# Steps of a hyperbolic pair moved into every second slot, both units together, in an attention kernel on one core

## The chip, the cores and the metric

One program on one core of one Trainium2 chip. The metric is the device time of one execution in microseconds (us). The engines are named as in the profile: PE (TensorE), DVE (VectorE), ACT (ScalarE), POOL (GpSimd), SP (SyncE, which here only issues DMAs).

## The reference

Input x is 4 x 2048 x 256 in float32. It is normalised, projected to 16 heads of 16 dimensions, and rotated. Three kinds of causal attention follow, then a projection, a normalisation and a soft mixture of 16 experts:

```python
outs.append(_sdpa(q[:, :N1], k[:, :N1], v[:, :N1], 1.0 / math.sqrt(HD)))          # 6 heads
outs.append(_hyp_attn(q[:, N1:N1 + N2], k[:, N1:N1 + N2], v[:, N1:N1 + N2], curvature))  # 4 heads
outs.append(_sdpa(qn, kn, v[:, N1 + N2:], math.sqrt(HD)))                          # 6 heads

# inside _hyp_attn, for every pair of query and key
arg = jnp.maximum(-curv * inner, 1.0 + 1e-07)
dis = jnp.sqrt(1.0 / curv) * jnp.arccosh(arg)
scores = 1.0 / (eps + dis) + causal_bias
```

So a plain head needs one exponential for each score. A hyperbolic head needs a square, a root, two logarithms, an exponential for the inverse, a subtraction of the row's maximum and a last exponential.

## The kernel before

Three blocks follow one another: the projection (`block_project`), the attention (`block_attend`), and the output projection with the experts (`block_experts`). Only the attention is touched by the change.

**Units and slots.** The attention works on units of 512 queries by 128 keys for a group of four heads. There are 40 units for each of four groups and four batches; three groups are plain and one is hyperbolic. At the causal diagonal (16 of each 40 units) a unit has a mask and keeps 512, 384, 256 or 128 of its queries, four units of each width. The program is laid out in 960 slots. Each slot has one plain exponential on ACT over two of the four heads (`exp_plain`, L1298), so a plain unit takes two slots. The two halves use two PSUM buffers in turn: `scores(s + 1)` (L1172, and L1175 for a diagonal unit's mask) waits until the exponential of slot s - 1 has freed its buffer.

**The pair.** Two hyperbolic units make a pair, 80 pairs in all. The steps of a pair on ACT are the root of both units (L1306, with a table load before it at L1302 and behind it at L1307), the distance of each unit (L1313), the logarithm for each half of the heads (L1319), the inverse of each unit (L1325), and the last exponential of each unit, called values (L1330). `STEPS_AT` gives the offset of each step from the pair's root in slots, and `PERIOD` the 12 slots between two roots. `hyp_passes` turns both into a list of steps for each slot, stretched slightly so that the last one ends in the last slot. In a slot ACT first does the plain exponential and then the steps.

**The other engines.** PE works in slots too: in slot s it does `scores(s + 1)`, the first half of the slot's side tasks, in an even slot the plain product with V of the unit before (L1195), the other side tasks, and the hyperbolic products of values two slots back. Side tasks are score matmuls whose result DVE takes from one of two side banks: "chunk" (L1213 on PE, L1491 on DVE) for row maxima, "take" (L1227, L1503) for the hyperbolic arguments, "rows" (L1236, L1508), "turn" and "untranspose". `side_plan` deals them out to slots by the time ACT is planned to spend in each slot, from the constants `ACT_US`, `ACT_COL` and `TABLE_US`; the eight takes of a pair stand at fixed slots, two in each of the slots 6 to 3 ahead of its root. POOL goes through each pair in a fixed order: the sum behind the root for the previous pair's two units (L1370; DVE does the other heads' at L1464), four squares of the new pair (L1365), and four subtractions for the previous pair (L1380, with the mask at L1385 on the diagonal). Values of a unit wait for its two subtractions, distance of a unit for its sum.

Of the kernel before, what the change touches and what calls it, by code (L numbers as in the profile page):

```python
# [58 lines left out]

NPAIR = NK // 2  # L60
PERIOD = 12
STEPS_AT = {"root": 0, "dist0": 4, "dist1": 5, "log0": 6, "log1": 7, "inverse0": 9, "inverse1": 10,
            "values0": 14, "values1": 15}

PACE = {"k": 2, "q": 1}

# [43 lines left out]
def hyp_passes():  # L110

    order = sorted((PERIOD * m + off, what, m) for m in range(NPAIR) for what, off in STEPS_AT.items())
    last = order[-1][0]
# [2151 lines left out]
```

## Time and profile before

| | |
|---|---|
| three timed runs | 3434.36, 3440.86, 3449.63 us, median 3440.86 |
| the profiled execution | 3441.52 us, of which 3439.7 us is the span from the first instruction to the last |
| busy share of the span | PE 77%, DVE 70%, ACT 82%, POOL 59% |
| mean granted TensorE clock | 0.858 of full speed |

The busy shares are means over three blocks with different limits. The slices of the page and a window over the attention alone tell them apart. A wait is given as the idle time of an engine just before an instruction, with what ended it.

### The profile page before, as it was taken

Reading aid. Unit: us, or ns where it says so; the run is one execution under the profiler, and the core shown is the slowest. Engines: PE = TensorE matmul, PEld = TensorE weight load, DVE = VectorE, ACT = ScalarE, POOL = GpSimd, SP = SyncE. Lnnn points to the kernel's source line nnn. Section 1 sums busy time; section 2 is a strip of 40 time slices with the busy share of each in tenths; the row PEclk is TensorE's granted clock in tenths of the full one; section 3 lists DMA queues with packets and bytes.
Section 4 is the critical chain, followed back from the end, with each engine's and each line's share of the span. In section 5 each row is a group of like instructions: output and inputs, shape, how many; then the busy total and the mean of one; then the engine's idle time right before and its main releaser. Section 6 shows DMA issues by size and latency. Waiting matters only on the chain. (4 is left out here: it accounts for less than half of the span.)

```text
span 3439.7 us, 42670 instructions
## 1 busy us (share of the span) xinstructions
PE 2660.2 (77%) x14988; PEld 1119.6 (33%) x14988; DVE 2417.3 (70%) x4343; ACT 2805.4 (82%) x3164; POOL 2041.5 (59%) x1434
## 2 busy tenths in 40 slices
PE   6777688787887777877877887887887864868776
PEld 3454422222222222222222222222222213757655
DVE  6988677778876767777677777766777725575562
ACT  4665589999999999999999999999999993342441
POOL 4655456767767677776777767766877762021121
PEclk9888799889888989989999888888899876877876
DMA  2364720212005020300502121040100005010100
GB/s 86 110 152 129 169 66 3 55 30 53 14 2 102 5 53 18 66 15 2 101 6 53 25 54 20 2 98 9 34 14 16 4 2 139 25 49 25 50 25 25
DMA packets 143268, 163.85 MB, mean 48 GB/s; under 512 B 49616, under 2 KB 119120, under 8 KB 141008
## 3 DMA queue, kind: packets, MB, share of 16 engines
q1 hardware_dynamic: 143056, 161.13, 20.4%
q8 instruction: 120, 1.97, 0.2%
q14 instruction: 92, 0.75, 0.1%
HBM read 108.53 MB, written 52.56 MB: 47 GB/s over the span
## 5 line engine op out<-in xcount | busy, mean ns | idle before, releaser
L1491 DVE TENSOR_REDUCE b_mxp<-b_side 128x1 f32<-128x512 f32 (+3 forms) x1600 | 908.6, 606 | 392.0 <-PE b_side L1213 239.2
L1365 POOL TENSOR_TENSOR b_EH<-b_A 128x1024 f32<-128x1024 f32 (+3 forms) x320 | 521.3, 1639 | 674.7 <-DVE b_A L1503 674.3
L1298 ACT ACTIVATE b_E<-b_score 128x1024 f32<-128x1024 f32 x960 | 842.7, 902 | 59.8 <-PE b_score L1175 34.2
L1380 POOL TENSOR_TENSOR b_A<-b_A,b_M 128x1024 f32<-128x1024 f32 (+3 forms) x320 | 672.6, 2120 | 15.9 <-ACT b_A L1325 15.9
L1195 PE MATMUL b_out<-b_E,b_V 128*17 128x512 f32 (+3 forms) x3840 | 526.1, 623 | 1.2 <-ACT b_E L1298 1.2
L1503 DVE TENSOR_SCALAR b_A<-b_side 128x512 f32<-128x512 f32 (+1 forms) x640 | 382.7, 632 | 160.6 <-PE b_side L1227 157.4
L1370 POOL TENSOR_TENSOR b_A<-b_A,b_EH 128x1024 f32<-128x1024 f32 (+3 forms) x160 | 389.9, 2457 | 3.1 <-ACT b_EH L1306 3.1
L1464 DVE TENSOR_TENSOR b_A<-b_A,b_EH 128x1024 f32<-128x1024 f32 (+3 forms) x160 | 341.3, 2170 | 21.9 <-ACT b_EH L1306 21.8
L1319 ACT ACTIVATE b_A<-b_A,k_eps_dis,k_root 128x1024 f32<-128x1024 f32 (+1 forms) x320 | 352.9, 1163 | 0.0
L1172 PE MATMUL b_score<-k_QS,k_KS 102*128 102x512 bf16 (+3 forms) x800 | 249.5, 387 | 95.0 <-ACT b_E L1298 83.6
L1313 ACT ACTIVATE b_A<-b_A 128x2048 f32<-128x2048 f32 (+3 forms) x160 | 266.2, 1664 | 11.6 <-POOL b_A L1370 11.4
L1330 ACT ACTIVATE b_A<-b_A 128x2048 f32<-128x2048 f32 (+3 forms) x160 | 265.0, 1656 | 9.1 <-POOL b_A L1385 6.2
L1306 ACT ACTIVATE b_EH<-b_EH,k_m_one 128x2048 f32<-128x2048 f32 (+3 forms) x160 | 270.7, 1739 | 1.0
L1325 ACT ACTIVATE b_A<-b_A 128x2048 f32<-128x2048 f32 (+3 forms) x160 | 267.0, 1670 | 0.0
L1213 PE MATMUL b_side<-b_KS,b_QS 102*128 102x512 bf16 (+3 forms) x568 | 204.3, 385 | 78.0 <-DVE b_mxp L1491 52.8
L1703 POOL TENSOR_TENSOR c_XN<-c_XN,c_beta 128x256 f32<-128x256 f32 x64 | 57.6, 930 | 342.1 <-DVE c_XN L1784 342.1
L1213 PE MATMUL b_side<-b_KS,k_QS 102*128 102x512 bf16 (+2 forms) x472 | 170.0, 390 | 57.1 <-DVE b_mxp L1491 46.0
L1172 PE MATMUL b_score<-b_QS,b_KS 102*128 102x512 bf16 (+1 forms) x480 | 155.4, 400 | 63.8 <-ACT b_E L1298 63.3
L1213 PE MATMUL b_side<-k_KS,k_QS 102*128 102x512 bf16 (+3 forms) x424 | 153.9, 389 | 65.0 <-DVE b_mxp L1491 51.5
L1172 PE MATMUL b_score<-k_QS,b_KS 102*128 102x512 bf16 (+1 forms) x480 | 147.8, 382 | 41.6 <-ACT b_E L1298 41.0
L505 POOL TENSOR_TENSOR a_QK<-a_T 128x256 f32<-128x256 f32 x64 | 83.4, 1303 | 147.0 <-DVE a_T L581 146.9
L1175 PE MATMUL b_score<-k_identb,k_neg_lowb 128*128 128x128 bf16 x768 | 165.9, 234 | 0.0
(231 smaller groups left out, 4662.6 us busy)
## 6 DMA issues: line engine op xcount, KB each, us to landing
parts<-a_TS SPq DMA_DIRECT2D x32, 768.0 KB
k_QS<-parts SPq DMA_DIRECT2D x132, 128.0 KB
b_M<-m_dram SPq DMA_DIRECT2D x16, 1024.0 KB, 5.2
v_dram<-a_V SPq DMA_DIRECT2D x16, 544.0 KB, 3.0
b_V<-v_dram SPq DMA_DIRECT2D x16, 544.0 KB, 5.1
a_X<-x SPq DMA_DIRECT2D x16, 512.0 KB, 7.1
y_dram<-b_YT SPq DMA_DIRECT2D x64, 128.0 KB, 2.0
c_Y<-y_dram SPq DMA_DIRECT2D x16, 512.0 KB, 6.6
```

What stands on the lines that cost most here:

```text
L1172: ins = t.matmul(score[half][:, x, c0:QT], KS[k_at[b, g]][0:KROWS, h, kb * P:(kb + 1) * P], stack[0:KROWS, h, q + c0:q + QT], start=True, ...
L1195: ins = t.matmul(obank[hyp][32 * h:32 * h + PW, c0:QT], V[:, v_at[b, g], kb, PW * h:PW * h + PW], probs[:, h, c0:QT], start=(kb == 0), sto ...
L1213: ins = t.matmul(out[:, 0:wide], stack[0:KROWS, h, q + j * P:q + (j + 1) * P], KS[k_at[b, g]][0:KROWS, h, c * QT:c * QT + wide], start=Tru ...
L1298: a.activation(E[:, n % 2, 2 * half:2 * half + 2, c0:QT], score[half][:, :, c0:QT], ACT.Exp).then_inc(e_ready, 1)
L1306: a.activation(x, x, ACT.Sqrt, bias=k["m_one"][:, :]).then_inc(root_done, 1)
L1319: ins = a.activation(x, x, ACT.Ln, bias=k["eps_dis"][:, :], scale=k["root"][:, h:h + 1])
L1365: g_.tensor_tensor(hyp_tile(EH, n, half), x, x, ALU.mult).then_inc(sq_done, 1)
L1370: g_.tensor_tensor(x, x, hyp_tile(EH, n, 1), ALU.add).then_inc(sum_pool, 1)
L1380: ins = g_.tensor_tensor(x, x, M[:, hh, c0:QT], ALU.subtract)
L1464: v.tensor_tensor(x, x, hyp_tile(EH, n, 0), ALU.add).then_inc(sum_dve, 1)
L1491: v.tensor_reduce(mxp[:, j * G + h, c:c + 1], src[:, 0:wide], AX_X, ALU.min if g == HYP_G else ALU.max).then_inc(side_free, 1)
L1503: v.tensor_scalar(A[:, u // 2 % 2, u % 2, h, c0:QT], src[:, c0:QT], ARG_MIN, None, ALU.max).then_inc(side_free, 1)
```

## The change

The offsets of the steps in `STEPS_AT` are changed and nothing else. The root stays at 0. The distances of both units go to slot 4 (from 4 and 5), both logarithms to 6 (from 6 and 7), both inverses to 8 (from 9 and 10), and both values to 14 (from 14 and 15), that is slot 2 of the next period.

```diff
 NPAIR = NK // 2
 PERIOD = 12
-STEPS_AT = {"root": 0, "dist0": 4, "dist1": 5, "log0": 6, "log1": 7, "inverse0": 9, "inverse1": 10,
-            "values0": 14, "values1": 15}
+
+STEPS_AT = {"root": 0, "dist0": 4, "dist1": 4, "log0": 6, "log1": 6, "inverse0": 8, "inverse1": 8,
+            "values0": 14, "values1": 14}
```

Counted from a root, steps stood in slots 0, 2, 3, 4, 5, 6, 7, 9 and 10 of the 12, and stand now in 0, 2, 4, 6 and 8. With the stretch, 37 of the 80 roots of the changed kernel lie in even slots and 43 in odd ones.

The first place is ACT's program from slot 300 to the start of the root of pair 25 in slot 304. Before:

```order
L1298 ACTIVATE b_E<-b_score0 128x1024
L1298 ACTIVATE b_E<-b_score1 128x1024
L1325 ACTIVATE b_A<-b_A 128x2048
L1298 ACTIVATE b_E<-b_score0 128x1024
L1325 ACTIVATE b_A<-b_A 128x4x384
L1298 ACTIVATE b_E<-b_score1 128x1024
L1298 ACTIVATE b_E<-b_score0 128x1024
L1302 ACT_TABLE_LOAD
L1306 ACTIVATE b_EH<-b_EH,k_m_one 128x4x256
```

After, the same slots (lines are one higher in the changed kernel):

```order
L1299 ACTIVATE b_E<-b_score0 128x1024
L1326 ACTIVATE b_A<-b_A 128x2048
L1326 ACTIVATE b_A<-b_A 128x4x384
L1299 ACTIVATE b_E<-b_score1 128x1024
L1299 ACTIVATE b_E<-b_score0 128x1024
L1299 ACTIVATE b_E<-b_score1 128x1024
L1299 ACTIVATE b_E<-b_score0 128x1024
L1303 ACT_TABLE_LOAD
L1307 ACTIVATE b_EH<-b_EH,k_m_one 128x4x256
```

The two inverses have moved together and ahead, and four plain exponentials now stand in a row before the table load, where two did.

The second place is ACT behind that root, slots 305 to 308, with the values of the pair before and the distances of this one. Before:

```order
L1298 ACTIVATE b_E<-b_score1 128x1024
L1298 ACTIVATE b_E<-b_score0 128x1024
L1330 ACTIVATE b_A<-b_A 128x2048
L1298 ACTIVATE b_E<-b_score1 128x1024
L1330 ACTIVATE b_A<-b_A 128x4x384
L1298 ACTIVATE b_E<-b_score0 128x1024
L1313 ACTIVATE b_A<-b_A 128x4x256
L1298 ACTIVATE b_E<-b_score1 128x1024
L1313 ACTIVATE b_A<-b_A 128x4x128
```

After:

```order
L1299 ACTIVATE b_E<-b_score1 128x1024
L1299 ACTIVATE b_E<-b_score0 128x1024
L1331 ACTIVATE b_A<-b_A 128x2048
L1331 ACTIVATE b_A<-b_A 128x4x384
L1299 ACTIVATE b_E<-b_score1 128x1024
L1299 ACTIVATE b_E<-b_score0 128x1024
L1314 ACTIVATE b_A<-b_A 128x4x256
L1314 ACTIVATE b_A<-b_A 128x4x128
```

The second values instruction has moved ahead of one exponential, and so has the second distance.

The third place is PE in slots 301 to 303, the same stretch as the first place. `b_score0` are the scores of even slots, `b_score1` those of odd ones, so the first row is the scores of slot 302. Before, down to the scores of slot 304:

```order
L1172 MATMUL b_score0<-k_QS1,k_KS1 128x512 x2
L1227 MATMUL b_side1<-b_QS2,b_KS2 128x256
L1227 MATMUL b_side0<-b_QS2,b_KS2 128x256
L1172 MATMUL b_score1<-k_QS1,k_KS1 128x512 x2
L1236 MATMUL b_side1<-k_identb,b_mparts 3x128 x8
L1213 MATMUL b_side0<-b_KS3,b_QS2 128x256
L1218 MATMUL b_side0<-k_identb,k_neg_upb 128x128
L1195 MATMUL b_out0<-b_E,b_V 17x512 x4
L1213 MATMUL b_side1<-b_KS3,b_QS2 128x512
L1213 MATMUL b_side0<-b_KS3,b_QS2 128x512
L1172 MATMUL b_score0<-k_QS1,k_KS1 128x512 x2
```

After, down to the scores of slot 305:

```order
L1173 MATMUL b_score0<-k_QS1,k_KS1 128x512 x2
L1228 MATMUL b_side1<-b_QS2,b_KS2 128x256
L1228 MATMUL b_side0<-b_QS2,b_KS2 128x256
L1173 MATMUL b_score1<-k_QS1,k_KS1 128x512 x2
L1237 MATMUL b_side1<-k_identb,b_mparts 3x128 x8
L1196 MATMUL b_out0<-b_E,b_V 17x512 x4
L1173 MATMUL b_score0<-k_QS1,k_KS1 128x512 x2
L1173 MATMUL b_score1<-k_QS1,k_KS1 128x512 x2
```

Between the scores of slot 303 (the first `b_score1`) and those of slot 304 there stood a task of rows, three chunks (one with its mask) and the product with V; now the rows and the product with V alone. Slot 303 itself has no task any more: the scores of slot 305 follow at once.

## Rows read from the trace of the kernel before

**Rows 1.** The page: busy time by engine, and ACT's busy tenths in 40 slices.
```profile
PE 2660.2 (77%) x14988; PEld 1119.6 (33%) x14988; DVE 2417.3 (70%) x4343; ACT 2805.4 (82%) x3164; POOL 2041.5 (59%) x1434
...
ACT  4665589999999999999999999999999993342441
```

**Rows 2.** The attention as one window, busy us of each engine, granted clock.
```profile
core 0: us, PE busy (x) PEld busy (x) DVE busy (x) ACT busy (x) POOL busy (x), PEclk, DMA share, GB/s
425.00:2860.00 2435.00, 1945.49 (x11309) 577.90 (x11302) 1753.32 (x2755) 2339.80 (x2158) 1717.53 (x1059) 0.88 0.17 34
```

**Rows 3.** ACT's waits in 430:2850: total us, times, longest us.
```profile
ACT b_E L1298 <- PE b_score L1172: 22.9, 30, 3.0
ACT b_E L1298 <- PE b_score L1175: 22.4, 25, 1.8
ACT b_A L1313 <- POOL b_A L1370: 11.4, 18, 1.3
...
ACT b_A L1330 <- POOL b_A L1385: 6.2, 9, 1.6
...
ACT b_A L1330 <- POOL b_A L1380: 2.4, 5, 0.8
```

**Rows 4.** ACT in order of time about one root: start us, us, instruction.
```profile
1522.41 1.01 ACT L1298 ACTIVATE b_E<-b_score 128x1024 f32<-128x1024 f32 x1
1523.81 1.02 ACT L1298 ACTIVATE b_E<-b_score 128x1024 f32<-128x1024 f32 x1 [0.40 <-PE b_score L1172]
1524.73 1.90 ACT L1325 ACTIVATE b_A<-b_A 128x2048 f32<-128x2048 f32 x1
1526.53 1.02 ACT L1298 ACTIVATE b_E<-b_score 128x1024 f32<-128x1024 f32 x1
...
1529.23 1.94 ACT L1298 ACTIVATE b_E<-b_score 128x1024 f32<-128x1024 f32 x2
...
1532.49 3.90 ACT L1306 ACTIVATE b_EH<-b_EH,k_m_one 128x2048 f32<-128x2048 f32 x2
```

**Rows 5.** PE in order of time, the same stretch.
```profile
1523.18 0.59 PE L1172 MATMUL b_score<-b_QS,k_KS 102*128 102x512 bf16 x2
1523.61 0.38 PE L1227 MATMUL b_side<-k_QS,b_KS 102*128 102x512 bf16 x1
1523.92 1.05 PE L1195 MATMUL b_out<-b_E,b_V 128*17 128x512 f32 x8
1524.90 0.39 PE L1227 MATMUL b_side<-k_QS,b_KS 102*128 102x512 bf16 x1
1525.13 0.59 PE L1172 MATMUL b_score<-b_QS,k_KS 102*128 102x512 bf16 x2
...
1530.31 0.60 PE L1172 MATMUL b_score<-b_QS,k_KS 102*128 102x512 bf16 x2 [0.65 <-ACT b_E L1298]
```

**Rows 6.** ACT ahead of another root, in order of time.
```profile
801.99 1.02 ACT L1298 ACTIVATE b_E<-b_score 128x1024 f32<-128x1024 f32 x1 [1.43 <-PE b_score L1172]
803.57 1.02 ACT L1298 ACTIVATE b_E<-b_score 128x1024 f32<-128x1024 f32 x1 [0.56 <-PE b_score L1172]
```

**Rows 7.** PE in the same stretch.
```profile
800.80 0.61 PE L1236 MATMUL b_side<-k_identb,b_mparts 128*3 128x128 bf16 x8 [1.34 <-DVE b_A L1503]
801.34 0.61 PE L1172 MATMUL b_score<-k_QS,b_KS 102*128 102x512 bf16 x2
801.88 1.05 PE L1195 MATMUL b_out<-b_E,b_V 128*17 128x512 f32 x8
802.87 0.60 PE L1172 MATMUL b_score<-k_QS,b_KS 102*128 102x512 bf16 x2
```

**Rows 8.** ACT at a diagonal unit, and the values behind that root.
```profile
1561.23 0.93 ACT L1298 ACTIVATE b_E<-b_score 128x512 f32<-128x512 f32 x2
...
1571.66 1.03 ACT L1298 ACTIVATE b_E<-b_score 128x1024 f32<-128x1024 f32 x1
1572.67 1.91 ACT L1330 ACTIVATE b_A<-b_A 128x2048 f32<-128x2048 f32 x1
```

**Rows 9.** POOL in that stretch.
```profile
1562.38 10.26 POOL L1380 TENSOR_TENSOR b_A<-b_A,b_M 128x1024 f32<-128x1024 f32 x4
1572.60 5.66 POOL L1370 TENSOR_TENSOR b_A<-b_A,b_EH 128x1024 f32<-128x1024 f32 x2
```

**Rows 10.** DVE with two side tasks.
```profile
1527.18 1.28 DVE L1491 TENSOR_REDUCE b_mxp<-b_side 128x1 f32<-128x512 f32 x2
```

## The prediction

> **What bounds the kernel now.** I read the page's busy line first: ACT has 82% of the span, more than any other engine [rows 1]. That is a mean over three blocks, so its slices come next: from the eighth to the thirty-third ACT is at 9 tenths or more, and about half busy outside [rows 1]. That stretch is the attention. Taken as one window it is 2435 us, of which ACT is busy 2339.8, PE 1945.5, DVE 1753.3 and POOL 1717.5 [rows 2]. So ACT sets the pace of the attention, and only 95 us of it are idle. The list of waits says where these are: 22.9 + 22.4 us ahead of plain exponentials, for scores (55 waits), 11.4 us ahead of distances (18 waits) and 6.2 + 2.4 us ahead of values (14 waits), for POOL [rows 3]. The rest is the fill at the block's start and gaps of some tens of ns.
>
> The change leaves every instruction of ACT as it is and only moves some. Outside the attention nothing changes. So the time can move only through ACT's waits: at best they go, which is worth 45.3 + 11.4 + 8.6 = 65 us; there is no such floor on the other side. The question is which new waits the order makes.
>
> **The move itself on ACT.** Neighbours on ACT overlap. An exponential of 1.02 us is followed by an inverse 0.92 us after its start, an inverse of 1.90 us by an exponential 1.80 us after, and two exponentials in a row take 1.94 us, 1.02 + 0.92 [rows 4]. So each instruction costs about 0.10 us less than its duration, whichever kind stands next to it, and 320 new neighbourhoods of step and step cost nothing and bring nothing. I take 0.
>
> The Trainium skill, page "ScalarE: Activation LUTs", section "What ACT_TABLE_LOAD costs", says that back-to-back ACTIVATEs overlap by about 93 ns. Read as a gain of putting like steps next to each other, that would be 320 x 0.093 = 30 us off, an estimate from the page. The rows above show the same overlap for mixed neighbours already, so it is no gain here.
>
> **Four exponentials in a row before each root (term A).** Before, the slots ahead of a root went exponential, inverse, exponential, inverse, exponential, exponential. Now both inverses come first and four exponentials follow. The scores of a slot may start only when the exponential two slots earlier has ended. Before, at least one step of 1.8 us and an exponential lay between that release and the need. In the row of four, the third and fourth have only one exponential of 0.92 us for cover.
>
> What PE needs for it: the score matmuls start 0.06 us after the exponential's end (1529.23 + 1.02 to 1530.31), take 0.59 us, and the waiting exponential starts 0.04 us later (1523.18 + 0.59 to 1523.81) [rows 4, 5]. That is 0.69 us, under 0.92: scores alone are hidden when the unit is wide. But PE works in order. In an even slot the product with V stands between two scores: 0.43 us from scores to what follows, 0.98 us from the product with V to what follows [rows 5]. If the root is in an even slot, this product stands exactly between the scores of the third and of the fourth exponential. Then 0.06 + 0.43 + 0.98 + 0.59 + 0.04 = 2.10 us on PE face two exponentials, 1.84 us: 0.26 us are lost for each such run. The same order can be seen in the trace before: rows, scores, product with V, scores ahead of an exponential that stood behind another, and there it waited 0.56 us, the one ahead of it 1.43 us [rows 6, 7]. On the diagonal the exponentials shrink (two of half width take 0.93 us [rows 8]) while PE's part, with its mask matmul, shrinks less: 0.06 + 0.3 + 0.5 + 0.5 + 0.04, about 1.4 us by halving what scales with width, plus up to 0.2 for masks, against 0.93, so some 0.6 to 0.8 us are lost. 12 of 40 units are narrow, and 4 more are wide with a mask.
>
> 37 roots lie in even slots: 0.6 x 0.26 + 0.1 x 0.46 + 0.3 x 0.8 = 0.44, and 37 x 0.44 = 16 us. For the 43 in odd slots only narrow units lose, about 0.7 us of PE's scores against 0.45 of exponential, for two exponentials, so 0.3 x 0.5 x 43 = 6 us. Some 60 side tasks remain in the slot just ahead of the roots, which the planner puts there; 60 x 0.05 = 3 us more. Together 25 us. Bounds: 37 x 0.26 = 10 us if narrow units lose nothing; 37 x (1.43 + 0.56) = 74 us if every even run is like the worst row.
>
> **Second values and second distance come one exponential earlier (term B).** Values of the second unit wait for POOL's fourth subtraction. POOL's chain is anchored on the takes, which DVE does in the slots 6 to 3 ahead of the root, so it doesn't come earlier with the values: squares, then four subtractions in 10.26 us, then two sums in 5.66 [rows 9]. In this pair the last subtraction ends at 1572.64 and the values start at 1572.67 behind an exponential that began at 1571.66 [rows 8, 9]: no wait is listed, and no room is left. With the values ahead of that exponential, ACT waits about 0.9 us. The same holds for the second distance. 14 values and 18 distances wait already [rows 3], so they have no room: (14 + 18) x 0.92 = 29 us at most. A wait at the values gives the distances room, and ACT's delay from term A gives the values room, about 0.4 us a pair, so I take half, 15 us. Lower bound 0, where POOL's chain starts earlier because the inverses, which the subtractions need too, come one to two slots earlier. Behind these instructions stand the exponential of the slot and then all of ACT, so such a wait is paid in full.
>
> **Side tasks pile up in slots with steps (term C).** The planner gives a slot tasks by ACT's time in it. Slots with two steps get more: outside the root's slots 117 hold five or more tasks (before 25) and 54 hold six or more (before 3), counted from the plan. The scores two slots on are queued behind them. Their cover is an exponential, two steps and an exponential: 2 x 0.92 + 2 x 1.80 = 5.44 us. DVE takes 0.64 us for a task [rows 10]; six tasks, scores and what surrounds them are 3.84 + 0.59 + 0.43 + 0.10 = 4.96 us, and the product with V partly lies under DVE's time. So six tasks just fit and a seventh, or a late start, doesn't. I charge the 54 slots with 0.25 us, 13 us, and take off 8 us for waits of before that lose their cause, above all those of the exponential that stood directly behind another after the logarithms, like the 0.40 us at 1523.81 [rows 4]. Net +5 us. Bounds: -45 us if all score waits of before go [rows 3]; +43 us if each of the 54 loses 0.8 us, the mean of the 55 score waits.
>
> **The rest.** SP issues the same DMAs. The 16 loads of row maxima into M come up to two slots earlier in SP's order and wait there for the subtractions of the pair before, which end some slots later; key and query loads queued behind them are placed 14 or more slots ahead of their use, so this costs nothing unless that lead is gone. The last values of the program move by one slot at narrow units, under 1 us.
>
> **Sum.** 25 + 15 + 5 = +45 us. The profiled execution took 3441.5 us, 0.7 us above the median of the timed runs. 3441.5 + 45 = 3487 us, 1.3% slower.
>
> **Rivals.**
> - *The cover holds (0 +- 17 us).* PE's 0.69 us is below 0.92 us in the wide units, the 0.26 us of the even runs is little, and a delay in one place gives room in the next. Then A and B are under 10 us each and waits saved elsewhere pay for them: 3441 us. Against it are the 0.56 us of [rows 6] and the pair with no room in [rows 8, 9]. Chance 0.18.
> - *Longer cover removes waits (faster).* The place is the scores behind a step slot. Before, one step and one exponential, 2.7 us, covered the scores of the exponential that stood behind another; now two steps do. If PE is early throughout, so that it has the scores of the third and fourth exponential ready within 0.92 us, the 45 us of score waits shrink to a third: 3441.5 - 30 = 3411 us. It decides if PE's work between two exponentials of the run stays below 1.84 us. For it: PE is idle 20% of the window [rows 2]. Against: the release rule holds PE back in the run however early it is. Chance 0.14.
> - *The piles win (much slower).* 54 slots at 0.8 us and A at its upper half: 43 + 50 + 15 = +108, 3550 us. For it: before, score waits reached 3.0 us [rows 3]. Against: the window of a step slot still fits six tasks. Chance 0.11.
> - *PE's clock falls.* PE would work in bursts with rests between them in the long step slots and starve in the rows of exponentials. The granted clock of the window is 0.88, so some stretches are at 1.2 GHz already [rows 2]. If every run of four met the lower level, its two scores would take about 0.4 us more each than the cover allows: 80 x 0.8 = 64 us, with B 79, 3520 us. The Trainium skill, "TensorE: Matmul & The Clock Gate", section "Why this matters for your kernels", warns of idle gaps between bursts of matmuls; that is this rival. Against it is that PE's total work and idle time are unchanged. Chance 0.07.
> - The change can't fail to do what it says: the order of the instructions is fixed by the program.
>
> **How the numbers follow.** My forecast has 0.50 and its own range is 3460 to 3515. The predicted time is its centre, 3487 us. The sum of the lower bounds lies at 3441.5 + 10 + 0 - 45 = 3406, that of the upper at 3441.5 + 74 + 29 + 43 = 3588; both ends need all terms to miss together. With the rivals the range is 3432 to 3540, which leaves out most of the faster case and half of the heavy one. A change under 0.5%, 17 us, can hardly be told from none here. Slower by more than that: nearly all of my forecast (0.48), 0.11 and 0.07, 0.66. Within: 0.18 and a little of my forecast, 0.20. Faster: 0.14.
>
> **What would show it.** Right: ACT's busy time in the attention is unchanged to a few us and its window longer by about the loss. Waits ahead of exponentials grow from 45 to about 75 us, and the growth stands at the third and fourth exponential ahead of a table load. Waits ahead of values grow from 8.6 to about 20 us. Neighbouring steps overlap by 0.10 us. Wrong: score waits that stay or shrink, waits ahead of values that stay (B), waits mainly behind step slots with six or more tasks (C too small), a granted clock below 0.85 in the attention, or longer ACT instructions.

## The result, and the profile after

The changed kernel takes 3691.1 us (median, 3683.9 to 3693.4), the kernel before 3442.1 us on the same chip: ratio 1.072, 95% interval 1.069 to 1.075. That is 249 us, where 45 were forecast. The sign was right, the size was wrong by a factor of five, and the time lies far outside the forecast range of 3432 to 3540 us.

The page after, busy line and ACT's slices:

```profile
PE 2764.6 (75%) x14988; PEld 1144.5 (31%) x14988; DVE 2436.8 (66%) x4343; ACT 2821.6 (76%) x3164; POOL 2042.2 (55%) x1434
...
ACT  5656588889898888888888888989988896434441
```

The attention as one window (its end is now near 3100 us), with the same columns as [rows 2]:

```profile
425.00:3110.00 2685.00, 2048.70 (x11304) 602.21 (x11297) 1771.68 (x2754) 2355.83 (x2156) 1720.25 (x1059) 0.84 0.15 30
```

Against [rows 2] the window is 250 us longer, with the same instructions. ACT is busy 16 us longer, its idle time grew from 95 to 329 us, and the granted clock fell from 0.88 to 0.84. From the first plain exponential to the last it is 2428.0 us before and 2679.9 after, 252 us more, which is the whole change of the span. So nothing of note happened outside the attention.

ACT's waits in it, to be read against [rows 3] (lines are one higher):

```profile
ACT b_E L1299 <- PE b_score L1173: 139.6, 92, 6.2
ACT b_E L1299 <- PE b_score L1176: 93.3, 65, 4.8
ACT b_A L1331 <- POOL b_A L1381: 27.0, 20, 2.8
ACT b_A L1331 <- POOL b_A L1386: 22.2, 17, 3.2
ACT b_A L1314 <- POOL b_A L1371: 16.0, 37, 1.0
```

Waits ahead of plain exponentials went from 45.3 to 232.9 us, ahead of values from 8.6 to 49.2, ahead of distances from 11.4 to 16.0. The 16 us of longer busy time are the overlaps of about 0.10 us that some 145 more waits break (257 against 112 over 0.06 us).

The profile's rows don't say in which slot an exponential stands, but the order does: the n-th row of that line is slot n. So I summed ACT's idle time over 0.06 us ahead of each plain exponential by its distance from the last root. In the tables "root+6" is the exponential six slots behind a root, "run" the three slots ahead of a root and the root's own, and "all" the waits ahead of plain exponentials, values and distances together (some 15 us of it are the fill at the block's start). All values are us, from one profiled execution each:

| kernel | root+3, +4 | root+6 | root+8 | run | values | distances | all |
|---|---|---|---|---|---|---|---|
| before | 1.4 | 16.4 | 0.0 | 17.1 | 9.1 | 11.6 | 79.3 |
| after | 5.7 | 149.5 | 0.5 | 61.1 | 49.4 | 16.9 | 312.1 |

The sum of the waits grew by 233 us; with the 16 us of lost overlap that is the 249 us. And 133 us of it stand at one place: the exponential six slots behind a root, two slots behind the distances. The forecast had looked for the loss in the run.

That place in order of time, about the pair of the order rows above. ACT first:

```profile
1286.40 1.93 ACT L1299 ACTIVATE b_E<-b_score 128x1024 f32<-128x1024 f32 x2
1288.21 1.59 ACT L1314 ACTIVATE b_A<-b_A 128x1024 f32<-128x1024 f32 x2
1289.67 1.04 ACT L1299 ACTIVATE b_E<-b_score 128x1024 f32<-128x1024 f32 x1
...
1294.69 1.02 ACT L1299 ACTIVATE b_E<-b_score 128x1024 f32<-128x1024 f32 x1 [3.53 <-PE b_score L1173]
```

PE in the same stretch:

```profile
1287.48 0.61 PE L1173 MATMUL b_score<-k_QS,k_KS 102*128 102x512 bf16 x2 [0.93 <-ACT b_E L1299]
1287.92 0.43 PE L1214 MATMUL b_side<-b_KS,k_QS 102*128 102x512 bf16 x2
...
1289.35 1.91 PE L1196 MATMUL b_out<-b_E,b_V 128*17 128x512 f32 x8
1291.19 1.03 PE L1214 MATMUL b_side<-b_KS,k_QS 102*128 102x512 bf16 x2
1292.16 1.90 PE L1196 MATMUL b_out<-b_A,b_V 128*17 128x512 f32 x16
1293.99 0.60 PE L1173 MATMUL b_score<-k_QS,k_KS 102*128 102x512 bf16 x2
```

PE's block of the distances' slot starts at 1287.48 with scores, when an exponential has freed the buffer. Then come five chunks, the plain product with V, and both hyperbolic products (x16). Only at 1293.99 follow the scores for which ACT waits. That is 6.5 us of PE in order, and ACT had 3.7 us of work to cover it (1287.42, the end of the first exponential, to 1291.16; the last 0.5 us of it are two short steps for the row maxima). The plain product takes 1.91 us here where it took 1.05 in [rows 5], and the two chunks behind it 1.03 us where the same two matmuls take 0.6: PE is at the lower of its two clock levels for these. That is 1.3 of the 3.53 us that ACT waits. The hyperbolic products behind them are at the upper level again.

**How long the block is over all pairs.** The same can be read for every pair: PE's block from the first score matmul behind the release to the last matmul of the scores for root+6, and ACT's cover from the release to the point where it could have started. What PE does at the lower level is read from its rows and the granted clock at their time. Means of 78 pairs (the first and the last are left out), us:

| kernel | start behind the release | length of the block | PE busy in it at the lower level | cover | wait at root+6 |
|---|---|---|---|---|---|
| before | 0.95 | 4.42 | 1.56 | 6.49 | 0.21 |
| after | 0.55 | 6.45 | 3.63 | 5.44 | 1.90 |

The cover shrank by 1.05 us and the block grew by 2.03. About half of that growth is the lower clock: by the ratio of 1.05 to 1.91 us for one product, 3.63 us at the lower level are 1.6 us longer than at the upper, against 0.7 before (an estimate). And 143 of the 148.5 us of these waits stand at the 63 pairs whose block ran partly at the lower level; at the other 15 the wait is 0.37 us each. The lower level was there before too, in 36 blocks, but behind a longer cover.

Two slots on, in the block of slot 6, lie as many tasks (4.8 on average, 4.5 in slot 4), and root+8 waits 0.5 us in all. That block has no hyperbolic product, it is 3.6 us long, ran at the lower level in one pair of 78, and the four logarithms give it 8.0 us of cover.

### The profile page after: what moved, and what is told of

Read it like the earlier page. It is cut to its first block and busy times, and to the rows that moved or that the text cites. A ratio compares the mean times of both kernels' runs of the same rounds, so it can differ in the third digit from the quotient of the medians.

```text
span 3691.6 us, 42671 instructions
## 1 busy us (share of the span) xinstructions
PE 2764.6 (75%) x14988; PEld 1144.5 (31%) x14988; DVE 2436.8 (66%) x4343; ACT 2821.6 (76%) x3164; POOL 2042.2 (55%) x1434
## 5 line engine op out<-in xcount | busy, mean ns | idle before, releaser
L1299 ACT ACTIVATE b_E<-b_score 128x1024 f32<-128x1024 f32 x960 | 816.5, 890 | 247.0 <-PE b_score L1173 139.6
L1381 POOL TENSOR_TENSOR b_A<-b_A,b_M 128x1024 f32<-128x1024 f32 (+3 forms) x320 | 700.0, 2206 | 11.5 <-ACT b_A L1326 11.5
L1196 PE MATMUL b_out<-b_E,b_V 128*17 128x512 f32 (+3 forms) x3840 | 544.9, 641 | 0.0
L1371 POOL TENSOR_TENSOR b_A<-b_A,b_EH 128x1024 f32<-128x1024 f32 (+3 forms) x160 | 365.3, 2302 | 3.1 <-ACT b_EH L1307 3.1
L1465 DVE TENSOR_TENSOR b_A<-b_A,b_EH 128x1024 f32<-128x1024 f32 (+3 forms) x160 | 350.0, 2224 | 20.4 <-ACT b_EH L1307 20.1
L1320 ACT ACTIVATE b_A<-b_A,k_eps_dis,k_root 128x1024 f32<-128x1024 f32 (+1 forms) x320 | 342.6, 1144 | 0.0
L1331 ACT ACTIVATE b_A<-b_A 128x2048 f32<-128x2048 f32 (+3 forms) x160 | 260.4, 1655 | 49.4 <-POOL b_A L1381 27.0
L1214 PE MATMUL b_side<-b_KS,b_QS 102*128 102x512 bf16 (+3 forms) x568 | 215.4, 405 | 79.5 <-DVE b_mxp L1492 61.1
L1314 ACT ACTIVATE b_A<-b_A 128x2048 f32<-128x2048 f32 (+3 forms) x160 | 259.0, 1657 | 17.0 <-POOL b_A L1371 16.0
L1326 ACT ACTIVATE b_A<-b_A 128x2048 f32<-128x2048 f32 (+3 forms) x160 | 255.4, 1648 | 0.0
L1173 PE MATMUL b_score<-k_QS,b_KS 102*128 102x512 bf16 (+1 forms) x480 | 153.6, 394 | 71.3 <-ACT b_E L1299 71.1
L1196 PE MATMUL b_out<-b_A,b_V 128*17 128x512 f32 (+3 forms) x1280 | 180.7, 695 | 1.9 <-ACT b_A L1331 1.9
L1173 PEld LDWEIGHTS b_score<-k_QS,k_KS 102*128 102x128 bf16 x800 | 71.3, 104 | 311.2 <-ACT b_E L1299 220.5
```

The source lines that it names most:

```text
L1173: ins = t.matmul(score[half][:, x, c0:QT], KS[k_at[b, g]][0:KROWS, h, kb * P:(kb + 1) * P], stack[0:KROWS, h, q + c0:q + QT], start=True, ...
L1196: ins = t.matmul(obank[hyp][32 * h:32 * h + PW, c0:QT], V[:, v_at[b, g], kb, PW * h:PW * h + PW], probs[:, h, c0:QT], start=(kb == 0), sto ...
L1214: ins = t.matmul(out[:, 0:wide], stack[0:KROWS, h, q + j * P:q + (j + 1) * P], KS[k_at[b, g]][0:KROWS, h, c * QT:c * QT + wide], start=Tru ...
L1299: a.activation(E[:, n % 2, 2 * half:2 * half + 2, c0:QT], score[half][:, :, c0:QT], ACT.Exp).then_inc(e_ready, 1)
L1320: ins = a.activation(x, x, ACT.Ln, bias=k["eps_dis"][:, :], scale=k["root"][:, h:h + 1])
L1371: g_.tensor_tensor(x, x, hyp_tile(EH, n, 1), ALU.add).then_inc(sum_pool, 1)
```

## The experiments

Three theories stood after the result. Q: PE's block of a slot with two steps is overfull, with piled tasks (T) and with both products (P), and the next scores stand behind it. R: the run of four exponentials is the cost. K: PE's lower clock is.

**One pair of steps at a time.** Four kernels, each the kernel before with one edit:

```diff
-"values0": 14, "values1": 15      e1_values
+"values0": 14, "values1": 14
-"dist0": 4, "dist1": 5            e2_dist
+"dist0": 4, "dist1": 4
-"inverse0": 9, "inverse1": 10     e3_inverse
+"inverse0": 8, "inverse1": 8
-"log0": 6, "log1": 7              e4_log
+"log0": 6, "log1": 6
```

e1_values changes one thing more, as the full change does: the last step then has the place 962 and not 963, so the stretch is another, and 39 of the 80 roots stand in a neighbouring slot (37 roots in even slots instead of 40). The other three leave all roots where they were.

> Only the values of both units together in slot 14; the other offsets as before. Theory Q (PE's queue): the products of both units with V now stand in one block of PE, ahead of the scores of the slot after the distances, and the second values come one exponential earlier for POOL. It expects +80 us (+60 to +120): waits ahead of values near 45 us instead of 9, and waits ahead of the exponentials 5 and 6 slots behind a root up by 30 to 60 us. Theory R (the run of four exponentials is the cost) expects only the waits at values, +30 to +40 us. Theory K (clock alone) expects under +20 us, since most slots keep one step each.

> Only the distances of both units together in slot 4; the other offsets as before. Theory Q: the planner deals slot 4 the chunks of two steps, and the exponential 6 slots behind the root waits for them; but the products of the two units stay in two blocks. It expects +50 us (+25 to +90), nearly all at that exponential. Theory R expects 0 to +10 us. Theory K under +20 us.

> Only the inverses of both units together in slot 8, which alone makes the run of four exponentials ahead of a root; the other offsets as before. Theory Q expects what the full change shows at the last three exponentials ahead of a root and at the root's slot, about 60 us less the 17 us of before: +45 us (+25 to +60). Theory R expects most of the 249 us here, at least +120 us. Theory K expects about a third of them, the long rest of PE being in slot 8, +50 to +90 us.

> Only the logarithms of both heads' halves together in slot 6; the other offsets as before. Theory Q expects nothing on its own: 0 us (-10 to +20), since PE's block of that slot holds no product of the hyperbolic units. Theory R expects 0. Theory K expects a quarter to a third of the loss, +50 us or more, since this slot is the longest but the root's.

| kernel | time, ratio (95%) | root+6 | root+8 | run | values | distances | all |
|---|---|---|---|---|---|---|---|
| e1_values | 3548.1, 1.033 (1.031 to 1.034) | 84.0 | 0.0 | 21.9 | 29.8 | 5.2 | 176.0 |
| e2_dist | 3487.7, 1.015 (1.012 to 1.017) | 56.3 | 0.0 | 11.7 | 9.3 | 15.6 | 111.5 |
| e3_inverse | 3527.8, 1.027 (1.025 to 1.028) | 13.5 | 0.0 | 78.8 | 21.2 | 14.7 | 160.2 |
| e4_log | 3504.1, 1.020 (1.016 to 1.023) | 25.8 | 20.4 | 46.4 | 14.9 | 12.5 | 146.4 |

Each of the four edits costs something, clear of noise even in e2_dist with its 1.5%. Together it is 334 us where the full change costs 249. Each puts the wait two or three slots behind the slot that was doubled on ACT, or, for the values, behind PE's block of their products. R as the one cause is out: the inverses alone cost 94 us, not 120 or more. But they cost twice what Q had expected and are four times my term A. The logarithms were expected to cost nothing by Q and cost 71 us, at root+8 and in the slot behind it. There is no hyperbolic product in those blocks, so this loss needs none: by the plan slot 6 gets 5.1 tasks there instead of 3.2, and three exponentials stand in a row behind it. K had expected over 50 us of e4_log, and that came. It had expected under 20 of e1 and e2, which cost 115 and 54, and e3 lost its 94 us at a granted clock of 0.858, the same as before. So the clock alone doesn't order the four either. The waits of e3_inverse:

```profile
ACT b_E L1297 <- PE b_score L1171: 56.7, 71, 3.4
ACT b_E L1297 <- PE b_score L1174: 54.8, 59, 2.7
```

Split by the parity of the root's slot, the waits of the last two exponentials before it and its own come to 1.44 us a run for even slots (39 runs) and 0.54 for odd (40) in e3_inverse, 0.96 (36) and 0.59 (43) in the full change, 0.11 and 0.06 before (the first root is left out). The surplus of even slots is what the product with V between two scores should give. The prediction had 0.44 us for an even run and 0.14 for an odd one.

**Tasks and products, in the changed kernel.** f1_plan lets the planner deal by the old offsets (and takes the old stretch for the steps too, so that 39 roots stand one slot off from the changed kernel; f3 and h1 do the same); f2_spread does the second unit's product one block later (and empties the output bank one slot later); f3_both does both; g1_charged makes the planner see the products:

```diff
-    flow, chain, ends = side_plan(passes, where)                 f1, f3
+    flow, chain, ends = side_plan(*hyp_passes(PLAN_AT))          (PLAN_AT: the offsets of before)
-    last = order[-1][0]
+    last = PERIOD * (NPAIR - 1) + 15                             (both for the plan and for the steps)
-                    for what, m in passes.get(s - 2, []):        f2, f3
-                        if what in ("values0", "values1"):
-                            values(2 * m + int(what[-1]), True)
+                    for back, which in ((2, "values0"), (3, "values1")):
+                        for what, m in passes.get(s - back, []):
+                            if what == which:
+                                values(2 * m + int(what[-1]), True)
+        load[where[f"values{n % 2}", n // 2] + 2] += 1.0         g1
```

> The changed kernel's order on ACT, but side tasks dealt to slots as the planner dealt them before (its times from the old offsets). Theory T (the tasks piled into step slots cause the waits 6 slots behind a root): that wait falls from 149 us to under 60 us; ahead of the root, where the old plan puts 2 tasks into slots that are now short, waits rise by up to 40 us. Net 3630 us (3590 to 3670), against 3691 of the full change. Theory P (the products of both units in one block of PE, whoever is piled there) expects that wait to stay over 110 us and the time at 3680 or above.

> The full change, but on PE the second unit's product with V one block later, as it stood before; the planner's rules are as in the changed kernel. Theory P: the wait 6 slots behind a root falls from 149 us to under 70 us, the time to 3610 (3580 to 3640). Theory T: it falls by 1 us for each of the 65 waits at most and mostly less, to about 110 us, 3655 us (3640 to 3680).

> Both: side tasks dealt as before and the second product one block later. If tasks and products together are the cause of the wait 6 slots behind a root, it falls to about 20 us, as before the change, and what stays is the run of four exponentials and the values: 3580 us (3540 to 3620). If it stays over 60 us, the cause lies in the order of the distances and their exponentials itself.

> The changed kernel, with a planner that also charges 1.0 us for each hyperbolic unit's product in the slot in which PE does it, so that slot 4 gets 2.0 side tasks on average instead of 4.5. If the block of slot 4 is overfull, the wait 6 slots behind a root falls from 149 us to under 50 us and the time to 3590 (3560 to 3620). If PE's slower clock is what makes the products long, the wait stays near 100 us and the time over 3640.

| kernel | time, ratio (95%) | root+6 | run | values | all |
|---|---|---|---|---|---|
| f1_plan | 3616.7, 1.051 (1.048 to 1.054) | 83.9 | 108.1 | 13.2 | 244.7 |
| f2_spread | 3667.4, 1.067 (1.065 to 1.068) | 106.0 | 69.6 | 57.9 | 285.9 |
| f3_both | 3573.8, 1.039 (1.038 to 1.041) | 40.1 | 91.3 | 23.1 | 192.8 |
| g1_charged | 3627.2, 1.055 (1.053 to 1.056) | 53.0 | 67.5 | 58.2 | 243.3 |

Both parts of Q show at root+6: without the piled tasks 84 us, without the second product 106, without either 40 (the 39 moved roots are in the first and the last of these). f1 pays part of it back in the run, since the old plan puts two tasks into slots that are short now. g1, which only takes 2.5 of 4.5 tasks out of the distances' slot, brings that wait to 53 us. f1 and f3 came within 13 and 6 us of the times expected, but with waits at root+6 of 84 and 40 us instead of under 60 and about 20, so part of that is luck. f2's time and wait both fit T (3655 and 110), not P (3610 and under 70). g1 is 37 us above its figure.

**The inverses back, the clock, and two edits of the kernel before.** h1_inverse_back is f3_both with `"inverse0": 9, "inverse1": 10`. h2_fill is the changed kernel with six extra matmuls of identity with identity at the end of the block behind each double slot. They write a side bank, so PE first waits there until DVE has freed it. h3_products is the kernel before with both hyperbolic products in the block of the first. g2_charged_before is the kernel before with g1's line.

```diff
+                    pe.wait_ge(side_free, n - 2 + 1 + TWO)        h2
+                    for _ in range(FILL):                         h2, FILL = 6
+                        t.matmul(sbank[n % 2][:, :].rearrange("p (a t) -> p a t", t=P), k["identb"][:, :],
+                                 k["identb"][:, :].unsqueeze(1).to_broadcast([P, 4, P]), start=True, stop=True)
-                        if what in ("values0", "values1"):        h3
-                            values(2 * m + int(what[-1]), True)
+                        if what == "values0":
+                            values(2 * m, True)
+                            values(2 * m + 1, True)
```

> The kernel with side tasks dealt as before and the second product one block later, and now also the inverses back at 9 and 10: distances, logarithms and values stay together in slots 4, 6 and 14. If the run of four exponentials is what was left there (79 + 11 us of waits), the time falls from 3574 to 3485 us (3465 to 3510) and the waits at a root and one slot ahead of it to under 15 us. If the rest is spread over the order as such, it stays over 3540.

> The changed kernel with six matmuls of no use in a side bank that PE holds anyway, at the end of the block behind each slot with two steps, where PE rests; they give PE 1.3 us of work there at its upper clock. If the lower clock is a cause (hyperbolic products of 1.91 us instead of 1.05 in 50 of 160 cases, granted clock 0.84 in the attention), the clock rises to 0.87 or more and the time falls by 20 to 80 us, to 3640. If the clock is only a symptom, the time stays at 3691 or grows by up to 30 us while the clock rises.

> The kernel before, all its offsets kept, but on PE both units' hyperbolic products in one block, that of the first unit's values. It isolates the two products in one block. Theory P+T (block full of tasks and products) expects +20 to +60 us, at the exponential 6 slots behind a root (16 us before, to 50). If the products are harmless without the piled tasks, it stays within 10 us of before.

> The kernel before, all its offsets kept, with a planner that charges 1.0 us for each hyperbolic unit's product in the slot in which PE does it. If an overfull block causes the 16 us of waits 6 slots behind a root and the 10 us three slots ahead of the next, this removes some 15 us: 3420 to 3430 us against 3440, 0.3 to 0.6% faster. If these waits come from other things, no change, or slower where the tasks that move fill other blocks.

| kernel | time, ratio (95%) | root+6 | run | values | all |
|---|---|---|---|---|---|
| h1_inverse_back | 3546.2, 1.032 (1.030 to 1.033) | 45.7 | 49.8 | 36.4 | 168.1 |
| h2_fill | 3836.3, 1.117 (1.115 to 1.118) | 142.6 | 230.9 | 24.8 | 460.0 |
| h3_products | 3469.5, 1.009 (1.007 to 1.011) | 43.5 | 18.9 | 9.3 | 104.4 |
| g2_charged_before | 3440.4, 1.001 (1.000 to 1.002) | 15.0 | 21.4 | 8.0 | 79.2 |

h1 was a miss: 61 us above its 3485, and over the 3540 that stood for a loss spread over the order as such. The waits at the root and one slot ahead are down to 15 us from 90, as expected of the run, but 29 us came three slots ahead of the root, behind the doubled logarithms, and the values' wait rose. h3 puts the second product in one block at +32 us in the kernel before, 27 of them at root+6, as expected. g2 won nothing, where 15 us were expected if overfull blocks made the waits of before. h2 lost 145 us, more than either of its two expectations. Its window:

```profile
425.00:3250.00 2825.00, 2295.84 (x13213) 766.96 (x13206) 1781.58 (x2752) 2363.20 (x2156) 1722.32 (x1056) 0.93 0.14 28
```

The clock rose from 0.84 to 0.93, above the 0.88 of before. Of the 1280 matmuls of hyperbolic products, 84 took over 0.9 us each, where it was 399 in the changed kernel and 112 before (at the upper level one takes 0.59 us). And still the wait at root+6 was 142.6 us, nearly the 149.5 without the filling. But that does not put K out. In the measure of above, h2 against the changed kernel:

| kernel | start behind the release | length of the block | PE busy in it at the lower level | cover | wait at root+6 |
|---|---|---|---|---|---|
| after | 0.55 | 6.45 | 3.63 | 5.44 | 1.90 |
| h2_fill | 1.61 | 5.38 | 0.69 | 5.38 | 1.83 |

The block got 1.07 us shorter, with 2.9 us less of it at the lower level, and it started 1.06 us later, since in 76 of the 78 pairs the filling stands directly ahead of it in PE's queue. The two cancel. So h2 shows that the lower clock is not the whole of the wait, as a block at the upper level that starts late waits too, and it leaves open what the changed kernel would gain at the upper clock alone. The 145 us that h2 lost on top stand where the filling is in the way, 153 us one slot ahead of the root. There PE waits for DVE to free the bank, then does the filling, and then the scores:

```profile
805.85 1.47 PE L1264 MATMUL b_side<-k_identb 128*128 128x512 bf16 x6 [0.21 <-DVE b_A L1520]
807.70 0.60 ACT L1315 ACTIVATE b_E<-b_score 128x512 f32<-128x512 f32 x1 [2.52 <-PE b_score L1176]
```

**The place of the tasks.** What was left was whether the number of tasks in PE's block counts, or where the block lies. PE's block of slot s starts when the exponential of slot s - 1 ends. So it runs beside the steps of slot s - 1, but the planner deals it tasks for the steps of slot s. With one step a slot the two are nearly the same. With two steps in every second slot they are opposite: the block with 5.4 us of cover gets the tasks, and the block behind it, beside which both steps run, gets few.

```diff
 def scalar_time(passes, s):
-    for what, m in passes.get(s, []):
+    for what, m in passes.get(s - 1, []):      i1, i2, i3, i5 (i2, i5 with g1's line)
 
-    for what, m in passes.get(s, []):          j1, j2
+    beside = [t for t in passes.get(s, []) if t[0] == "root"] + [t for t in passes.get(s - 1, []) if t[0] != "root"]
+    for what, m in beside:
```

> The changed kernel, with a planner that counts the steps of slot s-1 with the plain exponential of slot s, because PE's block of slot s runs beside those. The block behind a slot with two steps then gets the tasks (4.7 in slot 5, 1.4 in slot 4, before 1.5 and 4.5). If the place of the tasks is the cause, the wait 6 slots behind a root falls from 149 us to under 60 us and the time to 3590 (3550 to 3620). If the number of tasks per pair of slots is the cause, wherever they stand, the time stays within 25 us of 3691.

> As i1_shift, and the planner charges 1.0 us for each hyperbolic product: slot 4 gets 0.3 tasks. If place and products are all, the wait 6 slots behind a root is near that of before (16 us), what stays is the run of four exponentials and the values: 3540 us (3510 to 3580). If the wait stays over 50 us, something else holds PE there.

> The kernel before, offsets kept, with the planner's steps counted one slot later as in i1_shift. Its steps stand one to a slot, so little changes but at the root, whose 7.9 tasks go to the slot behind it. If the place rule is right it gives 0 to 20 us: 3420 to 3440 us. DVE's sums stand in that slot too, and if tasks there delay them, distances wait more and it is slower by 10 to 30 us.

> As i3_shift_before, with 1.0 us charged for each hyperbolic product. Charging alone gave 3440 against 3438 us, no gain. If place and charge work together, 3410 to 3430 us; if the root's slot is the weak place, 3440 to 3470 us.

> The changed kernel; the planner counts the steps of slot s-1 with slot s, but the root's in its own slot. Slot 4 gets 1.2 tasks (before the edit 4.5) and slot 5 gets 4.8. If the place of the tasks causes the wait 6 slots behind a root, that wait is near 60 us as in i1_shift, the waits 3 and 4 slots behind the root are under 10 us, and the time is 3600 us (3570 to 3630). If it is just passed on, waits of another slot grow by as much and the time stays above 3660.

> The kernel before with the same planner rule. i3_shift_before showed its waits 6 slots behind a root unchanged, so at most a few us can be won: 3425 to 3450 us. A loss of more than 20 us would say that tasks behind a step slot are worse placed even where steps stand one to a slot.

| kernel | time, ratio (95%) | root+3, +4 | root+6 | run | values | all |
|---|---|---|---|---|---|---|
| i1_shift | 3695.2, 1.075 (1.073 to 1.076) | 122.6 | 58.8 | 63.8 | 31.8 | 305.6 |
| i2_shift_charged | 3754.7, 1.091 (1.089 to 1.093) | 170.6 | 62.3 | 75.2 | 20.1 | 362.7 |
| i3_shift_before | 3638.8, 1.058 (1.057 to 1.060) | 199.7 | 19.5 | 20.3 | 6.7 | 268.0 |
| i5_shift_charged_before | 3648.8, 1.061 (1.060 to 1.063) | 230.7 | 10.7 | 19.3 | 2.7 | 279.3 |
| j1_beside | 3530.8, 1.026 (1.023 to 1.028) | 8.4 | 26.2 | 69.2 | 14.7 | 153.6 |
| j2_beside_before | 3443.1, 1.001 (1.000 to 1.002) | 5.0 | 9.8 | 15.9 | 16.0 | 84.8 |

i1, i2, i3 and i5 missed in their times; i1's is where it should have been if only the number of tasks counted. The wait at root+6 fell to 59 us in i1, as the place theory had it, but the rule moved the root's tasks too (7.8 at the root before the edit), into the slot in which DVE first waits for the roots and does its two sums. PE then stands before full side banks with the next scores behind. In the kernel before, i3, that costs 200 us by itself: DVE waits 170 us for roots where it was 22, and PE 481 us for DVE's row maxima where it was 161. With the root's tasks left in place, j1, both come out: root+6 is 26 us, and root+3, +4 is 8. Its time is 69 us below the 3600 that were expected of it. This is the changed kernel, its order on ACT untouched, with another deal of the same 2400 tasks, and it takes 3530.8 us instead of 3691.1. The block ahead of root+6 is 4.27 us long in it instead of 6.45, with 5.31 us of cover and 2.05 us at the lower level, and the wait is 0.31 us a pair. So another deal of the tasks alone removes 160 of the 249 us; part of what it brings comes by way of the clock, since the granted clock of the execution rose with it from 0.83 to 0.855. Its waits:

```profile
ACT b_E L1300 <- PE b_score L1174: 66.1, 69, 3.4
ACT b_E L1300 <- PE b_score L1177: 49.5, 61, 2.6
ACT b_A L1315 <- POOL b_A L1372: 13.6, 30, 1.0
ACT b_A L1332 <- POOL b_A L1387: 11.8, 15, 1.7
...
ACT b_A L1332 <- POOL b_A L1382: 2.6, 5, 0.7
```

No kernel beat the one before. j2 and g2, the two planner rules on the old offsets, are within 0.2% of it.

## Why the prediction was wrong

**The bound and the sign** were right. ACT sets the pace, its instructions didn't change, and the time moved through its waits alone: 233 us of waits and 16 us of overlap. (ACT's slices are at 9 tenths from the seventh on, not the eighth; nothing hangs on it.) Two of the prediction's signs of being wrong came: waits mainly behind step slots (though their blocks held 4.5 tasks on average, not six or more), and a granted clock below 0.85 in the attention.

**The move itself, taken as 0,** was right: two values of full and three-quarter width take 3.28 us together in the changed kernel, 1.91 + 1.48 - 0.11 by the durations of these widths. No gain of step beside step is to be seen. The change of 16 us in ACT's busy time comes from the waits.

**Term C, the piles, is the step that failed.** It was put at +5 us net, 0.25 us for each of 54 slots, and the wait at root+6 grew by 133 us. The prediction had counted the tasks correctly and had the window of 5.44 us correctly. It went wrong in four things. It left out the hyperbolic products: with the values in one slot, PE does both units' products in one block, and that is the very block to which the planner deals the distances' tasks. The working had 4.96 us of six tasks and scores against 5.44; the two products alone take 1.9 us more. h3_products prices the second one at 32 us in the kernel before, f2_spread at 24 in the full change. Then it let the plain product with V lie partly under DVE's time. In the block shown above it does not: while PE does it, DVE has one narrow chunk of 0.29 us to take and then stands idle for 2.09 us.

```profile
1291.84 1.29 DVE L1492 TENSOR_REDUCE b_mxp<-b_side 128x1 f32<-128x512 f32 x2 [2.09 <-PE b_side L1214]
```

It priced PE's work at the upper clock throughout, and here 3.6 of the block's 6.45 us are at the lower. And it took a block that just fits to lose nothing, without asking what the cover had been: by its own 0.92 and 1.80 us, 7.2 us where one step stands in each slot, now 5.4 and 9.0 by turns. j1_beside shows the size of it: giving the same tasks to the block that has the cover takes 160 us off.

**Term A, the run,** was right in mechanism and too small. 25 us were forecast; the waits in the run grew by 44 us in the full change and 52 us in j1_beside, and the inverses alone cost 94 us of time in e3_inverse. Even roots cost more than odd ones, as said. Of the 53 us at a root and one slot ahead of it, 28 stand behind PE blocks that ran wholly at the upper level. The 0.26 us for a wide run supposed PE idle at the release and at its upper clock. In the changed kernel, ahead of pair 25's root, a rows task and a product at the lower level stood there:

```profile
1272.42 0.69 PE L1237 MATMUL b_side<-k_identb,b_mparts 128*3 128x128 bf16 x5
...
1273.23 1.92 PE L1196 MATMUL b_out<-b_E,b_V 128*17 128x512 f32 x5
1275.08 1.25 PE L1173 MATMUL b_score<-k_QS,k_KS 102*128 102x512 bf16 x4
```

The root's exponential waited 2.44 us behind them, more than the 1.99 us a run of the term's upper bound.

**Term B, values earlier,** was forecast at 15 us. The values' waits grew by 40 us in the full change, and by 6 us in j1_beside, where the steps stand in the same slots. So the earlier place of the values costs little by itself, and most of the 40 us goes when the tasks are dealt otherwise. By which way is not shown. POOL idled 897 us before its squares, for DVE's takes, where it was 674 before, but in h2_fill it idled 1048 us and the values waited only 25. That the distances would wait more was right (+5 us).

**The rivals.** "The piles win" named the right place, at 0.11, and with 3550 us was still short of the time. It, too, lacked the products. "PE's clock falls", at 0.07, saw the fall come, from 0.88 to 0.84, but looked for its price in the runs of four. If each wait at root+6 were shortened by what the lower level adds to its block, at most 108 of the 149 us would go, and by the same measure 19 of the 53 us at a root and one slot ahead of it, both estimates from the rows; no run raised the clock and left the rest alone. The Trainium skill, page "TensorE: Matmul & The Clock Gate", section "Why this matters for your kernels", advises against idle gaps between bursts of matmuls. The trace agrees that the clock rises when the gaps are filled (0.84 without the filling, 0.93 with it), but following the advice with work of no use made this kernel 145 us slower, since the filling stood in PE's queue ahead of scores that ACT waited for.

What stays open: how the remaining 92 us of j1_beside divide between the run and small waits everywhere, and how much of the wait at root+6 would be left at the upper clock, between the 0.37 us a pair of the few blocks that ran there and the 1.90 of all.

## What to carry to other kernels

When steps are moved in a software pipeline, write down for each block of every in-order engine all that it must do between its release and the next hand-over, also work that follows a moved step at a fixed distance (here the products two slots behind the values), and set it against the cover that this block has, not the mean. Price PE's part at both levels of its clock: a block that fits at the upper one (0.55 + 6.45 - 1.6 = 5.4 us against 5.4 of cover, by the estimate above) overran here at the lower. A planner that deals work by slots must use the time beside which the block really runs: a rule that is one slot off costs nothing while slots are alike (1.001) and 160 us when they alternate. Before trusting such a rule's repair, look at what each moved task is queued behind; moving the root's eight tasks behind DVE's sums cost 200 us.

## What was not expected of the hardware

The granted clock could be raised by work of no use, from 0.84 to 0.93 of full speed in the attention, with 1909 additional matmuls, and the kernel became slower. The filling shortened PE's block ahead of root+6 by 1.07 us and delayed its start by 1.06. One row of a full-width product with V (a product has eight, which overlap) takes about 1.05 us at the lower level and 0.59 at the upper, and the whole product 1.91 and 1.05.
